# Ten blocks' weights in flight in place of four in a gated mixture-of-experts kernel

## What was changed

The number of weight buffers, of their semaphores, and the distance in blocks at which a load waits for an earlier block's second product go from 4 to 10. A buffer is 4 KB in each of the 128 partitions of the on-chip memory, so the buffers grow from 16 to 40 KB a partition.

```diff
 WARM_UP = 11
 FILL = 8
-WEIGHTS = 4
+WEIGHTS = 10
 AHEAD = 3
```

## The program it belongs to

```python
x = x + tanh(g_xattn[0]) * xattn(layernorm(x), ctx, ctx, q_mask, k_mask)
xf = layernorm(x).reshape(N, C)
shared = new_gelu(xf @ Wfc_s + bfc_s) @ Wproj_s + bproj_s
topk_p, topk_i = top_k(softmax(xf @ Wr), 2)          # normalised to sum 1, put into gate
for e in range(8):
    routed += (new_gelu(xf @ Wfc[e] + bfc[e]) @ Wproj[e] + bproj[e]) * gate[:, e:e+1]
x = x + tanh(g_ffn[0]) * (shared + routed)
```

## Baseline

| what | value |
|---|---|
| time, median of 3 runs (lowest to highest) | 132.69 us (131.26 to 134.41) |
| the profiled execution's own time / its span | 133.26 us / 131.5 us |
| granted TensorE clock, mean of the span | 0.939 |
| busy PE / DVE / ACT / POOL | 91.5 / 52.2 / 46.5 / 41.5 us |
| first block's first product starts / last transpose ends | 46.17 us / 116.57 us |
| chain that ended last: weights' DMA (w) | 28% of the span |
| weight load, 512 KB, median from issue to landing, of 23 | 3.7 us |
| mean DMA rate over the span | 137 GB/s |

### One profiled run, no edit

One profiled execution on the slowest core, in us unless ns is written; L12 is line 12 of the kernel. 1 busy time (PEld: TensorE's weight loads), 2 busy tenths in 40 slices (PEclk: granted clock), 3 DMA queues, 4 the chain that ended last, 5 costly groups with the idle time before them and its releaser, 6 DMA issues.

```text
span 131.5 us, 2289 instructions
## 1 busy us (share of the span) xinstructions
PE 91.5 (70%) x631; PEld 75.8 (58%) x631; DVE 52.2 (40%) x190; ACT 46.5 (35%) x115; POOL 41.5 (32%) x69
## 2 busy tenths in 40 slices
PE   5989969989999589376929487787766566850000
PEld 5977849854544389375829386676665565830000
DVE  0684278663980444032502222233423142210083
ACT  2256469727802335122412233332313041320070
POOL 7571005202057877730000004243222222265000
PEclk9999999999999999999986999999999999995555
DMA  2940000310005983767460737666566456001573
GB/s 70 258 159 0 5 0 2 106 54 2 0 9 137 336 320 70 258 181 249 152 214 0 186 140 202 203 218 248 188 203 189 174 158 201 20 20 60 148 212 119
DMA packets 11085, 17.99 MB, mean 137 GB/s; under 512 B 1345, under 2 KB 7490, under 8 KB 11074
## 3 DMA queue, kind: packets, MB, share of 16 engines
q1 hardware_dynamic: 7904, 14.71, 34.7%
q0 software_dynamic: 1024, 2.10, 5.9%
q10 hardware_dynamic: 2146, 1.05, 2.9%
HBM read 15.76 MB, written 2.10 MB: 136 GB/s over the span
## 4 chain that ended last, share of the span: by engine, by line
PE 52%; DMA 32%; ACT 5%; issue 4%; DVE 3%; POOLq 1%; POOL 1%; SPq 0%; DVEq 0%; ACTq 0%
DMA w<-in_w_all 28%; PE bank L422 12%; PE bank L430 10%; PE bank L287 8%; PE bank L337 5%; PE bank L343 5%; PE bank L282 3%; DMA y_pairs<-y_scratch 2%; PE bank L308 2%; DMA y_scratch<-y_sb,pair_row 2%; PE bank L330 2%; PE bank L319 1%; DVE res L780 1%; DVE res L776 1%; PE bank L413 1%
## 5 line engine op out<-in xcount | busy, mean ns | idle before, releaser
L422 PE MATMUL bank<-xgT,w 128*128 x184 | 27.1, 292 | 20.3 <-DMA w<-in_w_all 19.2
L422 PEld LDWEIGHTS bank<-xgT,w 128*128 128x128 f32 x184 | 23.1, 197 | 24.5 <-issue 24.4
L753 DVE TENSOR_TENSOR h_pre<-bank,small 128x512 f32<-128x512 f32 x23 | 15.9, 691 | 40.5 <-PE bank L422 40.5
L842 POOL DMA_INDIRECT y_scratch<-y_sb,pair_row x16 | 15.7, 981 | 47.5 <-ACT y_sb L545 44.4
L430 PE MATMUL bank<-h,w 128*128 128x128 f32 x184 | 24.7, 278 | 0.0
L541 ACT ACTIVATE h<-h_pre 128x512 f32<-128x512 f32 x23 | 14.5, 630 | 26.6 <-DVE h_pre L753 26.6
L430 PEld LDWEIGHTS bank<-h,w 128*128 128x128 f32 x184 | 22.9, 195 | 0.0
L836 POOL DMA_INDIRECT xg<-x2n_scratch,token_row x16 | 15.4, 962 | 9.4 <-DVE token_row L723 4.9
L287 PE MATMUL bank<-ident 128*128 128x128 f32 x82 | 12.7, 316 | 1.6 <-POOL ident L792 1.6
L287 PEld LDWEIGHTS bank<-ident 128*128 128x128 f32 x82 | 11.9, 229 | 1.6 <-POOL ident L792 1.6
L536 ACT ACTIVATE xgT<-bank 128x128 f32<-128x128 f32 x16 | 4.4, 276 | 23.7 <-PE bank L413 23.5
(11 more groups left out here) (121 smaller groups left out, 93.6 us busy)
## 6 DMA issues: line engine op xcount, KB each, us to landing
w<-in_w_all SPq DMA_DIRECT2D x23, 512.0 KB, 3.7
ctx_sb<-in_ctx_in ACTq DMA_DIRECT2D x2, 256.0 KB, 4.4
x_sb<-in_x SPq DMA_DIRECT2D x2, 256.0 KB, 4.3
shared_w<-in_w_all SPq DMA_DIRECT2D x1, 512.0 KB, 3.2
y_pairs<-y_scratch SPq DMA_DIRECT2D x4, 128.0 KB, 3.3
y_pairs<-y_scratch ACTq DMA_DIRECT2D x4, 128.0 KB, 3.8
out<-res SPq DMA_DIRECT2D x4, 128.0 KB, 1.8
x2n_scratch<-x2n SPq DMA_DIRECT2D x1, 256.0 KB, 2.3
```

The costliest lines, as they stand in the source:

```text
L422: last = nc.tensor.matmul(ps_f[j % 2][:, c * P:(c + 1) * P], w[:, j % WEIGHTS, c * P:(c + 1) * P], xgT[:, bass.ds(o, P)], start=True, stop ...
L753: nc.vector.tensor_tensor(h_pre[:, j % 3, :].rearrange("p (c s) -> p c s", c=C), ps_f[j % 2][:, :].rearrange("p (c s) -> p c s", c=C), bia ...
L842: nc.gpsimd.indirect_dma_start(out=y_dram[:, :], out_offset=bass.IndirectOffsetOnAxis(ap=pair_row[:, t:t + 1].bitcast(U32), axis=0), in_=y ...
```

## A guess before measuring

The prediction took weight delivery to bound the block loop: 19.2 us of waits plus 16 restarts of 0.26 us make 23.4 us, a ceiling of about 109 us. Leaving about 3 us of waits, it forecast 112 us, between 108 and 118.

## Measured

New time over old: 0.831, so faster.

The changed kernel took 109.78 us (median of 4 runs, 109.20 to 109.93) beside 133.43 us for the kernel before (4 runs, 131.26 to 134.41): 0.831 of its time, 95% interval 0.822 to 0.840. The ratio is formed from undisturbed runs alone, of the kernel before the two fastest, and so it is not the quotient of the two medians. The profiled execution took 109.93 us with a span of 108.2 us; the difference of the spans is 23.3 us. The order of the instructions on every engine is the same in both kernels, so all of it is a matter of when things start.

A forecast was written before the change was run, and what follows sets the result against it.

The forecast's parts named there:

- The sum of the gain: Block loop: sixteen waits for weights and their restarts, 19.2 + 16 x 0.26 = 23.4 us, all on the chain; ceiling 109 us.
- The term for the restarts: Block loop: a first product shows 1.15 us after a wait, 0.89 without, so each of sixteen waits costs another 0.26 us.
- the reserve of about 3 us for waits: Block loop: about 3 us of waits left, mostly while gathers or scatters share the DMA engines.
- The first: DMA engines: the best slice reached 336 GB/s with weights and gathers together; a step of 1.9 us asks for about 310.
- The second reading: DMA engines: 45 us of work for the 50 us from first load to the loop's new end, 90% full.
- The tail: Work behind the block loop: moves with the loop's end, unchanged.
- The rival: Deep weight queue starves gathers: 16 token tiles each 1.7 us late, weight supply unimproved, about 136 us; unlikely, slower given 0.02.

## Looking back

### Why the prediction was right

The time forecast was 112 us, between 108 and 118; measured were 109.78.

**The main cause.** With four weight buffers the load of a block could start only when the second product of the block four earlier had ended. From there to the first product that needs it took about 4.1 us (3.7 us from issue to landing in the median, the rest before the issue and before the restart), while TensorE had one step of 1.9 us left to do. TensorE waited sixteen times, 19.2 us in all. With ten buffers the load starts six steps earlier (that of the last block 13.8 us before its first product, in place of 4.6) and the waits are zero. That it is this distance, and not the buffers, was shown by giving the kernel ten buffers while each load still waited for the block four earlier: 131.88 us beside 132.09 us before, ratio 1.001 (0.985 to 1.018). That the needed distance is short was shown by six buffers alone: 110.08 us with 0.5 us of waits. And that no deep queue of loads is needed was shown by ten buffers with at most two loads in flight: 116.26 us in a single run, nearly three quarters of the gain.

**The sum of the gain** in the prediction was 19.2 us of waits and 16 restarts of 0.26 us (a first product takes 1.15 us after a wait and 0.89 us without), 23.4 us. The loop became 23.36 us shorter (70.40 to 47.04 us). The term for the restarts, read from two neighbouring pieces of the chain, is part of that agreement; the sum of waits alone would have fallen 4 us short. That the two agree so closely is luck, for smaller things cancelled. In both profiled executions TensorE spent a spell at the lower clock in the loop: about 1.4 us were lost before (a first product of 2.07 us at 68.29 us into the span) and about 1.1 us after (the first three first products with their transposes took 4.90 us, in place of 3.85 before). And from 74 us on, first products of the kernel after took 0.89 to 1.15 us without a wait, 0.7 us more in sum than at 0.89 us each; why was not tried.

**The step that was mis-sized** is the reserve of about 3 us for waits that a crowded DMA would leave. Measured were none. It rested on two readings. The first took the best slice before, 336 GB/s, as a sign of what the DMA engines can move; with the queue kept full they moved 384 to 408 GB/s in windows of 6 us from 50 to 68 us, at first with gathers among them. The best slice of a kernel that seldom has several loads in flight is no ceiling. The Trainium skill, page "HBM Reference", section "Specifications (TRN2)", says that a core that streams alone measures well above its paired share of about 358 GB/s, at about 425; the trace agrees, with 384 to 408 GB/s, above the first and under the second. The second reading weighed 45 us of DMA work against 50 us of loop, 90% (from the first load at 40.3 us to the new end, 116.57 - 23.4 us, it is 53), as if supply and demand ran side by side. They do not: ten buffers let the supply run ahead while the loop is young. It was closest there, with the second and third block's weights landing about 1 us before their use, and it was done at 79.2 us, 9 us before the last first product. Without the reserve the sum stood at about 109.3 us; the 2 us between forecast and result are this term.

**The tail** was said to move unchanged: it grew from 14.93 to 15.38 us. The chain of work that ends last goes there through a read-back of the pairs of 4.50 us in place of one of 3.06, and not through the same one. **The rival**, that gathers starve behind the deep queue, each tile coming 1.7 us late, had a true beginning: a gather's landing went from 3.9 to 5.8 us (medians). TensorE waited for none in either kernel; the gathers are issued every 1.25 us and used every 1.9 us or more, so they run ahead. The price set on the rival, 136 us, is 16 x 1.7 us on top of the 109 us that the sum of the gain leaves; on top of an unimproved weight supply, as its words have it, the same delays would make about 160 us.

**What bounds it now.** From 46 to 92 us TensorE is busy for 45.98 of 46 us. So more buffers have no wait left to remove; six did nearly the same in 24 KB a partition in place of 40, at 110.08 us.

### What to carry to other kernels

Find the round trip of a buffer: the end of its last use, the load, the work until its next release; divide by the blocks that share it, and compare with the bare work of one step. Here the round trip is 6.3 us, shared by two blocks fewer than there are buffers, since the second product of a block comes two steps after its first; a step of products takes 1.9 us. The quotient says that four buffers lose 1.25 us a step, five 0.2 and six nothing; measured were 133.43 us with four, 118.94 with five, 110.08 with six and 109.78 with ten. When a wait goes, count the restart behind it too, and do not take the best rate of a latency-bound kernel for the limit of its DMA.

### What the runs showed of the hardware

**Loads overlap for most of their time.** With ten buffers, a 512 KB load took 3.1 us at the least and 3.4 us in the median when it still had to wait for the block four earlier, 4.4 us in the median with at most two in flight, and 6.7 us in the kernel after, where up to six were in flight. But with the queue full and the gathers done, from 62 to 68 us, 408 GB/s are one load in 1.28 us. Some 2 us of a load alone are therefore not transfer (an estimate: 3.4 - 1.28). The Trainium skill, page "SBUF — State Buffer", section "The DMA setup-cost knee (why "@ 1 MiB" ≠ asymptote)", gives a fit of about 2 us plus the bytes at 436 GB/s, an estimate of 3.2 us for this load by that page; the trace agrees at the shortest load of the kernel before, 3.2 us; the median, 3.7 us, is longer.

Busy time by stage in the kernel after (window, its length, busy us and instructions of PE, PEld (TensorE loading its operand), DVE, ACT, POOL, then granted clock, DMA share, GB/s):

```profile
46.00:50.00 4.00, 4.00 (x23) 4.00 (x23) 1.39 (x2) 1.19 (x3) 2.92 (x4) 0.57 0.97 380
50.00:56.00 6.00, 6.00 (x57) 6.00 (x56) 2.95 (x6) 3.35 (x7) 4.65 (x5) 1.00 1.03 389
56.00:62.00 6.00, 6.00 (x56) 6.00 (x55) 2.95 (x6) 2.72 (x6) 0.95 (x1) 1.00 1.02 384
62.00:68.00 6.00, 6.00 (x56) 6.00 (x55) 3.07 (x7) 3.00 (x8) 0.00 (x0) 1.00 1.03 408
...
80.00:86.00 6.00, 6.00 (x55) 5.91 (x54) 3.12 (x7) 2.39 (x6) 2.95 (x3) 1.00 0.12 36
```

A second product took the same 0.89 us with the DMA engines at 408 GB/s and at 36: in this kernel the traffic into the on-chip memory did not slow TensorE.

**The clock fell once in each loop.** The mean granted clock is 0.57 from 46 to 50 us in the kernel after, and it was 0.50, the lower level of 1.2 GHz, in the kernel before in these stretches:

```profile
68.00:69.00 1.00, 0.71 (x3) 0.72 (x4) 0.00 (x0) 0.00 (x0) 0.00 (x0) 0.50 0.58 234
69.00:70.00 1.00, 1.00 (x7) 1.00 (x6) 0.00 (x0) 0.00 (x0) 0.00 (x0) 0.50 0.00 0
70.00:71.00 1.00, 1.00 (x6) 1.00 (x6) 0.49 (x1) 0.28 (x1) 0.00 (x0) 0.50 0.00 0
```

Before it fell, TensorE had been busy 2.54 of 5 us (63 to 68 us), a wait for weights of 2.52 us among them, and 1.41 of 3 us in the kernel after (43 to 46 us, at the start of the loop). Not every such stretch was followed by a fall: with six buffers TensorE was busy 1.74 of the same 3 us, and the granted clock stayed at 1.00 from 45 to 50 us. Nor did the longest wait of the kernel before bring one: TensorE was busy 0.21 us from 100.50 to 103.46 us, and the granted clock was 1.00 there and up to 108 us. What decides it was not tried.
